# Pair products of 39 fields from four copies per block in place of seven

**Trace summary.** One profiled execution on the slowest core, in us unless ns is written; L12 is line 12 of the kernel. 1 busy time (PEld: TensorE's weight loads), 2 busy tenths in 40 slices (PEclk: granted clock), 3 DMA queues, 4 the chain that ended last, 5 costly groups with the idle time before them and its releaser, 6 DMA issues.

```text
span 245.1 us, 3996 instructions
## 1 busy us (share of the span) xinstructions
PE 207.0 (84%) x1212; PEld 163.3 (67%) x1212; DVE 183.1 (75%) x340; ACT 148.0 (60%) x280; POOL 152.2 (62%) x161
## 2 busy tenths in 40 slices
PE   0277668398868599999998989999989899999896
PEld 0132435276645387888875778888757789888795
DVE  1477496789998887989797969798989797961201
ACT  2033446187868394959586849496968594965202
POOL 4877777777777777777777777777777770000000
PEclk9999958679999799999999999999999999999999
DMA  6302516153111111111111111111111110000000
GB/s 174 99 5 70 137 26 187 41 154 95 23 28 15 25 19 20 23 26 14 25 20 21 24 16 24 24 20 22 22 19 24 20 24 15 15 25 7 0 3 0
DMA packets 15592, 9.51 MB, mean 39 GB/s; under 512 B 7937, under 2 KB 14913, under 8 KB 15570
## 3 DMA queue, kind: packets, MB, share of 16 engines
q1 hardware_dynamic: 10578, 7.96, 11.8%
q0 software_dynamic: 4992, 1.29, 5.3%
HBM read 6.50 MB, written 0.00 MB: 27 GB/s over the span
## 4 chain that ended last, share of the span: by engine, by line
PE 45%; POOL 30%; issue 11%; DMA 6%; DVE 6%; ACT 1%; DVEq 0%; ACTq 0%; POOLq 0%
POOL gathered L414 27%; PE tower L768 7%; PE copies L718 7%; DMA gathered<-table,rows 5%; PE sums L732 4%; PE sums L734 4%; PE sums L733 4%; PE sums L804 4%; PE ring L757 3%; PE ring L758 3%; PE ring L759 3%; POOL tenth L414 3%; DVE turned L494 2%; PE ring L746 1%; PE sums L738 1%
## 5 line engine op out<-in xcount | busy, mean ns | idle before, releaser
L414 POOL DMA_INDIRECT gathered<-table,rows x144 | 140.4, 975 | 43.9 <-issue 38.4
L514 DVE TENSOR_TENSOR prod_lo<-prod,prod_hi 128x512 fp32r<-128x512 f32 x96 | 65.3, 694 | 2.7 <-ACT prod_hi L592 2.7
L506 DVE TENSOR_TENSOR prod<-first,copies 128x512 f32<-128x512 f32 x96 | 64.0, 681 | 3.2 <-ACT first L583 2.6
L592 ACT CAST prod_hi<-prod 128x512 fp32r<-128x512 f32 x96 | 58.2, 626 | 8.5 <-DVE prod L506 7.7
L718 PE MATMUL copies<-turned,sel_sb 128*128 128x512 bf16 x112 | 42.2, 428 | 22.0 <-DVE turned L494 21.9
L732 PE MATMUL sums<-prod_hi,w_hi 128*128 128x512 f32 x96 | 47.6, 496 | 0.1
L626 ACT COPY dots<-ring 128x320 f32<-128x320 f32 x62 | 42.5, 751 | 7.8 <-PE ring L759 6.9
L768 PEld LDWEIGHTS tower<-dots,w_sb 128*128 128x128 f32 x234 | 36.9, 190 | 4.7 <-issue 0.8
L734 PE MATMUL sums<-prod_hi,w_lo 128*128 128x512 f32 x96 | 39.2, 408 | 0.0
L768 PE MATMUL tower<-dots,w_sb 128*128 128x128 f32 x234 | 38.9, 276 | 0.2 <-ACT dots L626 0.2
L733 PE MATMUL sums<-prod_lo,w_hi 128*128 128x512 f32 x96 | 39.1, 408 | 0.0
(11 more groups left out here) (92 smaller groups left out, 256.2 us busy)
## 6 DMA issues: line engine op xcount, KB each, us to landing
diag<-columns SPq DMA_DIRECT2D x128, 20.0 KB
w_sb<-w SPq DMA_DIRECT2D x13, 192.0 KB, 2.6
gathered<-table,rows POOLq DMA_INDIRECT x144
wt_sb<-wt SPq DMA_DIRECT2D x4, 256.0 KB, 3.0
sel_f<-sel SPq DMA_DIRECT2D x1, 448.0 KB, 3.0
w0a<-w_ij SPq DMA_DIRECT2D x1, 448.0 KB, 4.6
w0b<-w_ji SPq DMA_DIRECT2D x1, 448.0 KB, 6.0
tenth<-table,rows POOLq DMA_INDIRECT x12, 2.3
```

What stands on the lines that cost most here:

```text
L414: return pool.indirect_dma_start(to, None, table, bass.IndirectOffsetOnAxis(ap=rows[:, at:at + 1], axis=0))
L506: nc.vector.tensor_tensor(prod[:, m % NPROD, :], first[:, k % 2, :], copies[n % 3][:], ALU.mult)\
L514: nc.vector.tensor_tensor(prod_lo[:, m % NPART, :], prod[:, m % NPROD, :], prod_hi[:, m % NPART, :], ALU.subtract).then_inc(lo_ready, 1)
L592: nc.scalar.copy(prod_hi[:, m % NPART, :], prod[:, m % NPROD, :]).then_inc(hi_ready, 1)
```

**Starting point.**

| what | value |
|---|---|
| time, median of 3 runs | 248.98 us (247.69 to 250.05) |
| the profiled execution's own time | 246.92 us |
| its span in the profile | 245.1 us |
| TensorE (PE) busy | 207.0 us (84%) |
| VectorE (DVE) busy | 183.1 us (75%) |
| GpSimd (POOL) busy | 152.2 us (62%) |
| ScalarE (ACT) busy | 148.0 us (60%) |
| chain that ended last | PE 45%, POOL 30%, issue 11%, DMA 6%, DVE 6%, ACT 1% |

**Task.**

```python
e = jnp.stack([tbl_0[ids[:, 0]], ..., tbl_38[ids[:, 38]]], axis=1)   # 512 x 39 x 16
x0 = xk = e
for W in (W0, W1):                                                   # 128 outputs each
    Wr = W.reshape(m, Hk, Hn)
    xk = jnp.einsum('bid,bjd,ijh->bhd', x0, xk, Wr)
    outs.append(xk)
z = jnp.sum(jnp.concatenate(outs, axis=1), axis=-1)
h = jnp.concatenate([z, dense_ctx], axis=1)
h = jnp.maximum(h @ W_top1 + b_top1, 0.0)
h = jnp.maximum(h @ W_top2 + b_top2, 0.0)
y = h @ W_top3
```

**Change tried.** All pairs of the 39 fields are covered by 128 rows of four fields each. Four copies per block (one for each place in a row) give six product tiles, one for each pair of places. Copies 0, 1 and 2 are stored to SBUF by ScalarE; copy 3 and, for the first product, copy 1 are read from their PSUM bank. The squares of all 39 fields stand in the seventh tile, three rows for each field (one low part of the square, one low part of the weight), chosen by a per-row factor 0 or -1 (`lows`) in place of a range of partitions. Unchanged are the numbers of product tiles, of their splits and of the matmuls into the sums.

```diff
@@ -30,43 +30,58 @@
 TENTHS = 3
 QUADS = 4
 TILES = 6
-LEFT = FIELDS * (FIELDS + 1) // 2 - TILES * P
+COPIES = 4
+PAIRS = [(m, n) for m in range(COPIES) for n in range(m + 1, COPIES)]
+SQUARES = 3
+FROM_BANK = [t for t, pair in enumerate(PAIRS) if pair == (0, 1) or pair[1] == COPIES - 1]
 QUAD = 32
...
-    tiles = []
-    for _ in range(TILES):
-        tiles.append([partners[i].pop() for i in first])
-    return tiles
+def quads():
+    ring, rest = 36, 3
+    found = []
+    for g in range(ring):
+        found.append([g, (g + 1) % ring, (g + 5) % ring, ring + g % rest])
+        found.append([g, (g + 2) % ring, (g + 10) % ring, (g + 17) % ring])
+        found.append([g, (g + 3) % ring, (g + 14) % ring, (g + 23) % ring])
+    for r in range(6):
+        a, b, c = ([r + 6 * n, r + 6 * n + 18] for n in range(3))
+        found.extend([a + b, a + c, b + c])
+    found.append([ring, ring + 1, ring + 2, 0])
+    found.append([0, 1, 2, 3])
+    assert len(found) == P
+    return found
+def ordered_quads():
+    rows = quads()
+    owner = [None] * P
+    def place(field, seen):
+        for p, row in enumerate(rows):
+            if field in row and p not in seen:
+                seen.add(p)
+                if owner[p] is None or place(owner[p], seen):
+                    owner[p] = field
+                    return True
+        return False
+    for _ in range(SQUARES):
+        for field in range(FIELDS):
+            assert place(field, set())
+    ordered = []
+    for field, row in zip(owner, rows):
+        lead = row[0] if field is None else field
+        ordered.append([lead] + [i for i in row if i != lead])
+    roles = [owner[:p].count(field) if field is not None else SQUARES for p, field in enumerate(owner)]
+    return ordered, roles
...
-    sel = np.zeros((P, TILES + 1, P), np.float32)
+    sel = np.zeros((P, COPIES, P), np.float32)
     back = np.zeros((P, WIDE), np.float32)
-    tiles = [first_of_pair(), *pair_tiles()]
-    for n, fields in enumerate(tiles):
-        for p, i in enumerate(fields):
+    for p, fields in enumerate(ordered_quads()[0]):
+        for n, i in enumerate(fields):
             for part in range(3):
                 sel[part_row(i, part), n, p] = 1
...
-    first, none = first_of_pair(), FIELDS * FIELDS
+    rows, roles = ordered_quads()
+    none = FIELDS * FIELDS
     ij = np.full((TILES + 1, P), none)
     ji = np.full((TILES + 1, P), none)
-    for t, second in enumerate(pair_tiles()):
-        for p, (i, j) in enumerate(zip(first, second)):
-            ij[t, p] = i * FIELDS + j
-            if i != j:
+    seen = set()
+    for p, row in enumerate(rows):
+        for t, (m, n) in enumerate(PAIRS):
+            i, j = row[m], row[n]
+            if frozenset((i, j)) not in seen:
+                seen.add(frozenset((i, j)))
+                ij[t, p] = i * FIELDS + j
                 ji[t, p] = j * FIELDS + i
-    for n in range(3):
-        for i in range(LEFT):
-            ij[TILES, FIELDS * n + i] = i * FIELDS + i
-    return ij, ji
+        if roles[p] < SQUARES:
+            ij[TILES, p] = row[0] * FIELDS + row[0]
+    assert len(seen) == FIELDS * (FIELDS - 1) // 2
+    lows = np.zeros((P, 2), np.float32)
+    for p, role in enumerate(roles):
+        if role in (1, 2):
+            lows[p, role - 1] = -1
+    return ij, ji, lows
...
@@ -116,10 +136,10 @@
 STEPS = TILES + 1
-TENSOR = dict(first=-3.51, second=(-3.43, -3.32, -3.09, -2.19, -1.71, -0.56),
+TENSOR = dict(copy=(-3.51, -3.43, -3.32, -3.09),
               tile=(-0.0, 1.0, 2.0, 3.0, 4.0, 6.0), sum_squares=5.68, columns=-0.86, x1=8.68,
               dot=(10.74, 10.9, 11.77, 12.05))
-SCALAR = dict(first=-2.73, high=(-1.73, -1.71, -0.8, -0.66, 4.2, 4.84), squares=2.8, sums=6.9, columns=0.41,
+SCALAR = dict(lead=-2.73, third=-2.72, second=-0.9, high=(-1.73, -1.71, -0.8, -0.66, 4.2, 4.84), squares=2.8, sums=6.9, columns=0.41,
               x1=10.57, dot=(12.12, 12.27, 13.05, 13.06))
 VECTOR = dict(product=(-4.16, -4.1, -3.16, -1.71, -1.14, -0.22), low=(-2.36, -1.86, -1.18, -0.66, 2.03, 3.28),
...
+        8: ("copy", 1, 0), 9: ("copy", 1, 2)}
...
         w0_lo = sb("w0_lo", [P, TILES, P], F32R)
-        first = sb("first", [P, 2, COLS])
+        stored_copy = sb("stored_copy", [P, COPIES - 1, 2, COLS])
         prod = sb("prod", [P, NPROD, COLS])
         prod_hi = sb("prod_hi", [P, NPART, COLS], F32R)
...
@@ -452,8 +474,8 @@
             dve.wait_ge(ready, 5)
             nc.vector.tensor_tensor(w0_lo[:], w0a[:, 0:TILES, :], w0_hi[:, 0:TILES, :], ALU.subtract).then_inc(ready, 1)
-            nc.vector.tensor_tensor(w0_hi[QUAD:2 * QUAD, TILES, :], w0a[QUAD:2 * QUAD, TILES, :],
-                                    w0_hi[QUAD:2 * QUAD, TILES, :], ALU.subtract).then_inc(ready, 1)
+            nc.vector.scalar_tensor_tensor(w0_hi[:, TILES, :], w0_hi[:, TILES, :], lows_sb[:, 0:1], w0a[:, TILES, :],
+                                           ALU.mult, ALU.add).then_inc(ready, 1)
             nc.vector.memset(diag[:].bitcast(F32), 0.0).then_inc(zeroed, 1)
             nc.vector.memset(columns[:, :, :, 0, FIELDS:WIDE].bitcast(F32), 1.0).then_inc(zeroed, 1)
...
@@ -497,13 +519,19 @@
             def product(k, t):
                 m = TILES * k + t
-                n = copy_no["second", k, t]
-                dve.wait_ge(first_ready, k + 1)
-                dve.wait_ge(copied, n + 1)
+                left, right = PAIRS[t]
+                n = copy_no["copy", k, right]
+                dve.wait_ge(stored_ready[left], k + 1)
+                if t in FROM_BANK:
+                    dve.wait_ge(copied, n + 1)
+                    other = copies[n % 3][:]
+                else:
+                    dve.wait_ge(stored_ready[right], k + 1)
+                    other = stored_copy[:, right, k % 2, :]
                 if m >= NPROD:
                     dve.wait_ge(lo_ready, m - NPROD + 1)
-                nc.vector.tensor_tensor(prod[:, m % NPROD, :], first[:, k % 2, :], copies[n % 3][:], ALU.mult)\
+                nc.vector.tensor_tensor(prod[:, m % NPROD, :], stored_copy[:, left, k % 2, :], other, ALU.mult)\
                     .then_inc(prod_ready, 1)
             def low(k, t):
...
@@ -516,8 +544,9 @@
             def square_low(k):
                 dve.wait_ge(square_hi, k + 1)
-                half = square_parts[64:P, k % 2, :]
-                nc.vector.tensor_tensor(half, square[64:P, k % 2, :], half, ALU.subtract).then_inc(square_ready, 1)
+                of = square_parts[:, k % 2, :]
+                nc.vector.scalar_tensor_tensor(of, of, lows_sb[:, 1:2], square[:, k % 2, :], ALU.mult, ALU.add)\
+                    .then_inc(square_ready, 1)
             def columns_low(k):
                 n = ring_no["columns", k]
...
@@ -573,14 +602,18 @@
                 nc.scalar.copy(columns[:, k % 2, :, 0, 0:FIELDS], by_sub(ring[n % 2])[:, :, 0:FIELDS])\
                     .then_inc(ring_drained, 1)
-            def store_first(k):
-                n = copy_no["first", k]
+            def store_copy(k, c):
+                n = copy_no["copy", k, c]
                 act.wait_ge(copied, n + 1)
+                if c == 1:
+                    act.wait_ge(prod_ready, TILES * k + 1)
                 if k >= 2:
                     act.wait_ge(prod_ready, TILES * (k - 1))
-                    act.wait_ge(squared, k - 1)
-                nc.scalar.copy(first[:, k % 2, :], copies[n % 3][:]).then_inc(first_ready, 1)
+                    if c == 0:
+                        act.wait_ge(squared, k - 1)
+                nc.scalar.copy(stored_copy[:, c, k % 2, :], copies[n % 3][:]).then_inc(stored_ready[c], 1)
             def high(k, t):
                 m = TILES * k + t
...
@@ -592,12 +625,12 @@
                 nc.scalar.copy(prod_hi[:, m % NPART, :], prod[:, m % NPROD, :]).then_inc(hi_ready, 1)
             def square_both(k):
-                act.wait_ge(first_ready, k + 1)
+                act.wait_ge(stored_ready[0], k + 1)
                 if k >= 2:
                     act.wait_ge(square_ready, k - 1)
                     act.wait_ge(square_used, k - 1)
-                nc.scalar.activation(square[:, k % 2, :], first[:, k % 2, :], ACT.Square).then_inc(squared, 1)
+                nc.scalar.activation(square[:, k % 2, :], stored_copy[:, 0, k % 2, :], ACT.Square).then_inc(squared, 1)
                 act.wait_ge(squared, k + 1)
                 nc.scalar.copy(square_parts[:, k % 2, :], square[:, k % 2, :]).then_inc(square_hi, 1)
...
@@ -703,19 +737,18 @@
             def copy_rows(what):
                 n = copy_no[what]
-                kind, k = what[0:2]
-                e = 0 if kind == "first" else 1 + what[-1]
-                if kind == "first":
+                k, c = what[1:]
+                if c == 0:
                     pe.wait_ge(turned_ready, k + 1)
                 if n >= 3:
-                    was = copy_order[n - 3]
-                    if was[0] == "first":
```

(37 more changed lines are left out.)

**Estimate beforehand.** The prediction took GpSimd's gathers to bound nearly the whole kernel, and TensorE the stretch behind them. There 0.7 + 0.4 - 0.3 = 0.8 us less took 248.98 us to 248.2 us, range 246.0 to 250.2 us.

**Effect.** New time over old: 1.0112, so slower.

| | before | after |
|---|---|---|
| time, median of 26 runs each | 248.22 us (246.69 to 251.47) | 251.32 us (249.05 to 254.14) |
| ratio after to before | 1 | 1.0112, 95% interval 1.0086 to 1.0137 |
| the profiled execution's own time | 246.92 us | 250.85 us |
| its span | 245.1 us | 249.0 us |

The kernel is slower by 1.1%. Each trace is of one execution: that of before lies 1.3 us under its median, that of after 0.5 us under, so the 3.9 us between the two spans are somewhat more than the 3.1 us between the medians. The parts of the page of after that answer to those of before: the first line, the chain, and the costliest group (busy us, mean ns of one, idle before).

The account below looks back on a forecast made before the run.

Parts of the forecast that it names:

- The gathers set the pace.: Nearly the whole kernel: GpSimd's 156 gathers, 1.28 us each with issue, fill 199.7 us, from 3.17 to 202.26 us.
- The change leaves it the same gathers: Blocks 0 to 14: gathers stay as they are, so TensorE's savings shorten nothing; only the 43 us behind can move.
- VectorE waits 0.3 us more for ScalarE.: Behind the last gather: two more ScalarE stores per block, about 0.59 us each, delay VectorE by 0.3 us.
- the stated counter-case: Every block: longer start makes ScalarE's order hold up VectorE, lag piles up, some 252 us; slower by over 1% given 0.14.
- Behind the last gather 0.8 us less.: Last 43 us, TensorE the limit: 0.7 us from three fewer copies, plus 0.4 earlier start, minus 0.3 delay.

**Why the prediction was wrong.**

The prediction said 248.2 us, 0.8 us less than the 248.98 us it started from; measured were 251.32 us, 1.1% more than the 248.22 us of before. The main cause is that GpSimd's gathers, which set the pace, are held while VectorE runs an operation with both inputs in SBUF, and that the change moves VectorE's operations against the gathers so that more time is lost so: in the two traces the 156 gathers take 156.1 us in place of 151.9, and the last one ends 4.3 us later, of which 3.9 us reach the end.

- **"The gathers set the pace."** Right. GpSimd's waits for other engines cost it nothing, before or after: its idle time is 43.9 us in front of the 144 gathers in both, 0.30 us each.
- **"The change leaves it the same gathers", so their 200 us stay.** This is the step that failed. The number stayed, the duration did not. A gather was taken to last 0.98 us; in truth most last 0.94 us and the mean of 975 ns already held 5 us of being held (156 gathers, 151.9 us against 146.6 at 0.94); in the changed kernel it is 9.5 us. The mean of a group beside its most frequent value would have shown it. The Trainium skill, page "SBUF — State Buffer", section "Who interferes with whom", says that a DVE instruction with two SBUF inputs contends with a GpSimd instruction that reads SBUF; the traces agree, for the gather takes its row numbers from SBUF: of 364 gathers that start in a product with one input in a PSUM bank none took over 0.97 us, while in the changed kernel 24 of the 79 that start in a two-input product, low part or square did.
- **What in the change moved them.** The larger part of the added loss is not in the operations that the change made or altered: from 20 us on the gathers lose 6.0 us in place of 2.3 in VectorE's low parts, which are as before but come at other moments, and 1.7 us in the two new products per block with both inputs in SBUF. Three parts of the change have a share, and none alone is the cause. Put into the kernel before one at a time they cost: two products per block with both inputs in SBUF 0.26% (interval -0.04 to 0.57), a pause of VectorE before product 3 0.47%, the new form of the squares' low part 0.55%. Taken out of the changed kernel one at a time, the pause (by an earlier store, which moved about half of it to the low parts) or the squares' form gave nothing that can be measured in 4 runs each (1.0104 and 1.0102 of before, intervals of 0.5 to 0.7% to either side, against 1.0112), the products 0.4%. Only with all three taken out was the loss gone: 247.95 us, 0.999 of before (0.9957 to 1.0024), with the four copies and ScalarE's 32 more stores still there. So those stores and the copies, on balance, cost 0.24% at most. How each part shifts the gathers is argued from the steps of 1.25 us and 1.20 us, not shown; nor is it shown that the gathers' time of before comes back with the loss, for the trace of the version without the three parts still has 154.4 us of gathers.
- **"VectorE waits 0.3 us more for ScalarE."** Too small. Product 3 waits for the store of copy 1 in nearly every block, 10.6 us from 20 to 205 us and 0.9 us behind the last gather, since that store stands behind two dot copies. The lag does not pile up, as the stated counter-case had it: VectorE still waits 19.9 us for gathers in that stretch (20.9 before). So that counter-case, some 252 us, came near the time without being its reason.
- **"Behind the last gather 0.8 us less."** The sign was right, the size half: 42.45 us in place of 42.84. These are single executions: the other versions of the changed kernel took 41.5 to 41.9 us there, the versions of the kernel before 43.3 to 44.4. So the saving was there and was, if anything, larger than forecast; that the pause before product 3 eats a part of it is not shown, for with all products from the bank, where that product still waited, it took 41.6 us too.

**What to carry to other kernels.**

Where indirect gathers on GpSimd set the pace, their duration is not a constant: look at the spread of single gathers, not the mean, and at what VectorE was doing when a long one began. Moving an input of a VectorE operation from PSUM to SBUF, or only shifting operations in time by half a step, can cost the gathers more than the engine that was relieved gives back. And when parts of a change are taken back one at a time without effect, that does not clear them: try each alone in the old kernel, and all together.

**What was not expected of the hardware.**

- A gather that starts after a two-input operation of VectorE began takes longer by what is left of that operation, less 0.11 to 0.13 us (0.39 us with 0.52 us left); this held for all 273 such gathers of the eleven traces. One that starts within the first 0.02 us of it mostly is not held (17 of 307 were), and holds VectorE little: at 143.39 us in the changed kernel a gather and a low part start together, the gather takes 0.94 us, and the low part 0.72 us in place of 0.69. The 403 low parts that start 0.1 to 0.8 us into a gather, in all eleven traces, took 0.69 us at most.
- The two engines come near to falling into step: with 1.25 us from gather to gather and 1.20 us from product to product, gathers that start in bank products go on doing so for several operations, and where VectorE's operations stand against the gathers decides what a block loses. From 20 us on that was 4.1 us in all in the kernel before and 8.3 us in the changed one.
